# Rope attention on one core: maxima of two heads in 64-row tiles, weightings in two halves of queries per step

## What was changed

Maxima tiles come in pairs, one of each head of the pair. Each is a matmul over 48 rows (two of the query's three parts, all three of the key's) in place of 72: the even head's in array rows 0 to 47, the odd head's in rows 64 to 111, from new buffers QO and KO that two more loads per pair fill. The ring's order is made of 32 pairs per pass, one after each pair's scores, so that every tile of the ring has its turn in the same order for both engines. The weightings of a step are split: the first 256 queries of all four heads behind the first pair's maxima, the other 256 behind the second's. `mp` lies in rows of KO that the loads leave free.

```diff
--- before.py
+++ after.py
@@ -237,6 +237,8 @@
         buffers = dict(
             Q=sb("ra_q", [P, 2, GH, SEQ], BF16),
             K=sb("ra_k", [P, 2, GH, SEQ], BF16),
+            QO=sb("ra_qo", [P, 2, GH // 2, SEQ], BF16),
+            KO=sb("ra_ko", [P, 2, GH // 2, SEQ], BF16),
             VA=sb("ra_va", [P, 2, KT, GH, VW]),
             PR=sb("ra_p", [P, 2, GH, BT]),
         )
@@ -484,25 +486,41 @@
     STEPS = HALVES * KT
     PH = GH // 2
     TILES = PH * KT * HALVES
-    LOADS = PH * 2
-
-
-
-    LATE = 3
+    LOADS = PH * 2 + 2
+    HD2 = P // 2
+
+
+
+
+
+    MROWS = 2 * PARTS * DH
+    EVEN, ODD = slice(0, MROWS), slice(HD2, HD2 + MROWS)
+    LATE = 4
+
+    def pairs_of(uses):
+        return [list(uses[i:i + 2]) for i in range(0, len(uses), 2)]
+
     REST = [(1, c) for c in range(TILES // 2, TILES)]
     FIRST = [(0, c) for c in range(TILES)]
     BEGIN = [(1, c) for c in range(TILES // 2)]
+
+    HALF = pairs_of(REST + FIRST + BEGIN)
+    HALF[(TILES // 2 + LATE) // 2 - 1].append(("turn", 1))
+    HALF[(TILES // 2 + TILES + LATE) // 2 - 1].append(("turn", 0))
+    RING = [use for half in HALF for use in half]
+    assert len(HALF) == 2 * STEPS and [len(half) for half in HALF].count(2) == len(HALF) - 2
     PRO = FIRST + BEGIN[:LATE] + [("turn", 0)] + BEGIN[LATE:]
-    RING = REST + FIRST[:LATE] + [("turn", 1)] + FIRST[LATE:] + BEGIN[:LATE] + [("turn", 0)] + BEGIN[LATE:]
     assert len(RING) % 3 == 0
-    Q, K, VA, PR = (buffers[k] for k in ("Q", "K", "VA", "PR"))
+    Q, K, QO, KO, VA, PR = (buffers[k] for k in ("Q", "K", "QO", "KO", "VA", "PR"))
     vc = sb("ra_vc", [P, 2, KT, GH * DH])
     ot = sb("ra_ot", [P, 2, BT])
     mh = sb("ra_mh", [P, 2, PH * KT, HALVES])
     m = sb("ra_m", [P, 2, PH * KT])
     nm = sb("ra_nm", [PH * KT, P])
     nr = sb("ra_nr", [PH * KT, P])
-    mp = sb("ra_mp", [PH * KT, 2, 2, PARTS, P], BF16)
+
+    mp = KO[0:PH * KT, :, :, :].rearrange("p a b s -> p (a b s)")[:, 0:4 * PARTS * P].rearrange(
+        "p (a b w s) -> p a b w s", a=2, b=2, w=PARTS)
     s_qk = [[sem(f"ra_qk{p}_loaded{u}") for u in range(2)] for p in range(2)]
     s_mr = [[sem(f"ra_max_rows{p}_{u}") for u in range(2)] for p in range(2)]
     s_vl = [sem(f"ra_v_loaded{u}") for u in range(2)]
@@ -531,6 +549,11 @@
                         [0, PARTS], [SEQ, PARTS * DH], [1, SEQ]])).then_inc(s_qk[pair][u], 16)
                     sp.dma_start(Q[0:STK, u, j, :], bass.AP(q.tensor, q.offset, [
                         [SEQ, PARTS * DH], [0, PARTS], [1, SEQ]])).then_inc(s_qk[pair][u], 16)
+                k, q = KK[GH * n + PH * pair + 1, :, :, :], QQ[GH * n + PH * pair + 1, :, :, :]
+                sp.dma_start(KO[ODD, u, pair, :], bass.AP(k.tensor, k.offset, [
+                    [0, 2], [SEQ, PARTS * DH], [1, SEQ]])).then_inc(s_qk[pair][u], 16)
+                sp.dma_start(QO[ODD, u, pair, :], bass.AP(q.tensor, q.offset, [
+                    [SEQ, 2 * DH], [0, PARTS], [1, SEQ]])).then_inc(s_qk[pair][u], 16)
             def values(n, u):
                 sp.dma_start(vc[:, u, :, :], V[n].rearrange("(t p) c -> p t c", p=P)).then_inc(s_vl[u], 16)
@@ -593,9 +616,13 @@
                     pe.transpose(PS[0:PH * KT, 5 + place % 3, 0:P], m[:, use[1], :], IDN[:, :]).then_inc(s_tile, 1)
                 else:
                     pair, c = use
-                    j, t, h = PH * pair + c // (KT * HALVES), c // HALVES % KT, c % HALVES
-                    pe.matmul(PS[:, 5 + place % 3, :], Q[0:KMAX, u, j, t * P:(t + 1) * P],
-                              K[0:KMAX, u, j, h * BT:(h + 1) * BT], start=True, stop=True).then_inc(s_tile, 1)
+                    t, h, odd = c // (PH * HALVES), c // PH % HALVES, c % PH
+                    if odd:
+                        queries, keys = QO[ODD, u, pair, :], KO[ODD, u, pair, :]
+                    else:
+                        queries, keys = Q[EVEN, u, PH * pair, :], K[EVEN, u, PH * pair, :]
+                    pe.matmul(PS[:, 5 + place % 3, :], queries[:, t * P:(t + 1) * P], keys[:, h * BT:(h + 1) * BT],
+                              start=True, stop=True).then_inc(s_tile, 1)
             def scores(n, s, pair, u):
                 ub, step = behind(s, pair, u)
@@ -605,20 +632,22 @@
                                    Q[0:KROWS, ub, j, (step // KT) * BT:(step // KT + 1) * BT], start=True, stop=True)
                 mm.then_inc(s_st[pair], 1)
-            def weigh(s, u, pairs=(0, 1), start=None):
+            def weigh(s, u, part, pairs=(0, 1), start=None):
+
+                cols = slice(part * BT // 2, (part + 1) * BT // 2)
                 for pair in pairs:
                     ub, step = behind(s, pair, u)
                     for j in (PH * pair, PH * pair + 1):
-                        mm = pe.matmul(PS[VW * j:VW * (j + 1), 4, :], VA[:, ub, step % KT, j, :], PR[:, s % 2, j, :],
-                                       start=(s % KT == 0) if start is None else start, stop=(s % KT == KT - 1),
+                        mm = pe.matmul(PS[VW * j:VW * (j + 1), 4, cols], VA[:, ub, step % KT, j, :], PR[:, s % 2, j, cols],
+                                       start=part == 0 and (s % KT == 0 if start is None else start), stop=(s % KT == KT - 1),
                                        skip_group_check=True)
-                mm.then_inc(s_pv, 1)
-
-            def rings(n, u, it, done, quarters):
-
-                while done < len(RING) * quarters // (4 * STEPS):
-                    use = RING[done]
+                if part == 1:
+                    mm.then_inc(s_pv, 1)
+
+            def rings(n, u, it, done, half):
+
+                for use in HALF[half]:
                     if use in (FIRST[0], BEGIN[0]):
                         pe.wait_ge(s_qk[use[0]][1 - u], 16 * LOADS * (it + 1 + u))
                     ring(len(PRO) + len(RING) * n + done, len(PRO) + done, use,
@@ -635,7 +664,8 @@
             pe.wait_ge(project.s_set, project.SETS)
             pe.wait_ge(project.s_one, 16)
             pe.wait_ge(s_va, 1)
-            weigh(0, 1, start=True)
+            for part in range(2):
+                weigh(0, 1, part, start=True)
             for it in range(ITERS // 2):
                 for u in range(2):
                     n = 2 * it + u
@@ -646,21 +676,25 @@
                                 pe.wait_ge(s_mr[pair][u], 16 * PARTS * (it + 1))
                             scores(n, s, pair, u)
-                            done = rings(n, u, it, done, 4 * s + 2 + pair)
-                        if s % KT == 1:
-                            pe.wait_ge(s_of, 2 * n + s // KT + 1)
-                        if s == 1:
-                            pe.wait_ge(s_va, n + 1)
-                        weigh((s - 1) % STEPS, u if s else 1 - u)
-                        done = rings(n, u, it, done, 4 * s + 4)
+                            done = rings(n, u, it, done, 2 * s + pair)
+                            if pair == 0:
+                                if s % KT == 1:
+                                    pe.wait_ge(s_of, 2 * n + s // KT + 1)
+                                if s == 1:
+                                    pe.wait_ge(s_va, n + 1)
+
+                                pe.wait_ge(s_exp[1], STEPS * n + s)
+                            weigh((s - 1) % STEPS, u if s else 1 - u, pair)
             for s in range(KT):
                 scores(ITERS, s, 1, 0)
                 if s == 1:
                     pe.wait_ge(s_of, 2 * ITERS + 1)
-                weigh((s - 1) % STEPS, 0 if s else 1, (1,) if s else (0, 1))
+                for part in range(2):
+                    weigh((s - 1) % STEPS, 0 if s else 1, part, (1,) if s else (0, 1))
             pe.wait_ge(s_exp[1], STEPS * ITERS + KT)
-            weigh(KT - 1, 0, (1,))
+            for part in range(2):
+                weigh(KT - 1, 0, part, (1,))
         @block.scalar
         def _(act):
@@ -721,7 +755,8 @@
                                       ALU.subtract).then_inc(s_mp, 1)
                 else:
                     pair, c = use
-                    dve.tensor_reduce(mh[:, pair, c // HALVES, c % HALVES:c % HALVES + 1], PS[:, bank, :],
+                    t, h, odd = c // (PH * HALVES), c // PH % HALVES, c % PH
+                    dve.tensor_reduce(mh[:, pair, KT * odd + t, h:h + 1], PS[:, bank, :],
                                       AX.X, ALU.max).then_inc(s_max, 1)
                     if c == TILES - 1:
                         dve.wait_ge(s_max, number + 1)
```

## The computation

```python
def _L0_ffn_ref(src, ...):                     # called twice
    q = (src @ Wq).reshape(Bb, Tt, H, DH).transpose(0, 2, 1, 3)
    k = (src @ Wk_c @ Wk).reshape(Bb, Tt, H, DH).transpose(0, 2, 1, 3)
    v = (src @ Wv_c @ Wv).reshape(Bb, Tt, H, DH).transpose(0, 2, 1, 3)
    q = _apply_rope(q, sin, cos)
    k = _apply_rope(k, sin, cos)
    attn = jnp.einsum('bhqd,bhkd->bhqk', q, k) / np.sqrt(DH)
    attn = jax.nn.softmax(attn, axis=-1)
    sa = jnp.einsum('bhqk,bhkd->bhqd', attn, v)
    ...
x = x + 0.5 * _L0_ffn_ref(_layernorm(x), ...)
x = x + _L0_attn_ref(_layernorm(x), ...)       # linear attention
x = x + 0.5 * _L0_ffn_ref(_layernorm(x), ...)
x = x + 0.5 * _L1_ffn_ref(_layernorm(x), ...)
x = x + _L1_attn_ref(_layernorm(x), ...)       # causal attention
x = x + 0.5 * _L1_ffn_ref(_layernorm(x), ...)
```

## The kernel as it stood

| | before |
|---|---|
| median of 3 runs | 4359.01 us |
| profiled execution: time, span | 4364.21 us, 4362.4 us |
| mean granted TensorE clock | 0.934 |
| TensorE matmul busy | 3889.5 us (89%) |
| VectorE busy | 3131.0 us (72%) |
| ScalarE busy | 2039.5 us (47%) |
| L597 maxima matmuls, 2144 | 751.1 us busy |
| L604 score matmuls, 2080 | 622.7 us busy |
| L613 weighting matmuls, 4192 | 570.1 us busy |
| L724 VectorE maxima, 2144 | 1342.0 us busy, 681 ns each; idle before them 99.4 us, of it 90.2 us until L597 |
| L677 exponentials, 1040 | 1011.8 us busy, 1021 ns each |

### Its profile

One profiled execution on the slowest core, in us unless ns is written; L12 is line 12 of the kernel. 1 busy time (PEld: TensorE's weight loads), 2 busy tenths in 40 slices (PEclk: granted clock), 3 DMA queues, 4 the chain that ended last, 5 costly groups with the idle time before them and its releaser, 6 DMA issues. The chain is left out here.

```text
span 4362.4 us, 63827 instructions
## 1 busy us (share of the span) xinstructions
PE 3889.5 (89%) x23153; PEld 1780.7 (41%) x23153; DVE 3131.0 (72%) x6950; ACT 2039.5 (47%) x3038; POOL 1105.5 (25%) x944
## 2 busy tenths in 40 slices
PE   5999999968889869999999688676999999999876
PEld 2222222254444432222222544673444444444376
DVE  6999999926666679999999266665556555565476
ACT  2577777731144425777777311342444444444334
POOL 1000000000123110000000001563445554454466
PEclk8899999979989988999999799687999999999978
DMA  4111111120030032111111300440000000000045
GB/s 111 45 43 39 40 43 44 38 97 1 20 85 1 1 83 52 39 39 44 43 41 39 99 0 1 136 132 25 2 2 2 2 2 2 2 2 2 17 129 144
DMA packets 323362, 184.06 MB, mean 42 GB/s; under 512 B 169926, under 2 KB 283258, under 8 KB 323050
## 3 DMA queue, kind: packets, MB, share of 16 engines
q1 hardware_dynamic: 306698, 145.33, 12.6%
q0 software_dynamic: 14624, 34.37, 3.1%
q10 hardware_dynamic: 1728, 0.28, 0.0%
HBM read 109.91 MB, written 68.68 MB: 41 GB/s over the span
## 5 line engine op out<-in xcount | busy, mean ns | idle before, releaser
L724 DVE TENSOR_REDUCE ra_mh<-PS 128x1 f32<-128x512 f32 x2144 | 1342.0, 681 | 99.4 <-PE PS L597 90.2
L677 ACT ACTIVATE ra_p<-PS 128x1024 f32<-128x1024 f32 x1040 | 1011.8, 1021 | 476.5 <-PE PS L604 468.4
L597 PE MATMUL PS<-ra_k,ra_q 72*128 72x512 bf16 x2144 | 751.1, 392 | 15.2 <-DVE ra_mh L724 9.0
L604 PE MATMUL PS<-ra_q,ra_k 75*128 75x512 bf16 x2080 | 622.7, 380 | 1.7
L613 PE MATMUL PS<-ra_p,ra_va 128*32 128x512 f32 x4192 | 570.1, 608 | 0.3
L2203 ACT ACTIVATE ca_p<-PS 128x1024 f32<-128x1024 f32 (+3 forms) x384 | 311.1, 810 | 503.4 <-PE PS L2113 373.8
L2263 DVE TENSOR_REDUCE ca_mh<-PS 128x1 f32<-128x512 f32 (+3 forms) x768 | 388.2, 552 | 184.9 <-PE PS L2073 155.9
L597 PEld LDWEIGHTS PS<-ra_k,ra_q 72*128 72x128 bf16 x2144 | 202.0, 97 | 671.0 <-DVE ra_mh L724 503.5
L572 POOL DMA_DIRECT2D o_heads<-ra_ot x134 | 70.5, 531 | 1555.6 <-ACT ra_ot L683 1555.6
L2241 POOL TENSOR_TENSOR ca_s<-ca_s,ca_p 128x1024 f32<-128x1024 f32 (+3 forms) x256 | 411.1, 1606 | 210.6 <-ACT ca_p L2203 204.9
L2104 PE MATMUL PS<-ca_q,ca_k 64*128 64x512 f32 (+3 forms) x1536 | 340.9, 521 | 0.0
(11 more groups left out here) (270 smaller groups left out, 5440.3 us busy)
## 6 DMA issues: line engine op xcount, KB each, us to landing
ra_k<-k_parts SPq DMA_DIRECT2D x136, 144.0 KB
ra_q<-q_parts SPq DMA_DIRECT2D x136, 144.0 KB
o_heads<-ra_ot POOLq DMA_DIRECT2D x134, 128.0 KB, 2.8
ao_ot<-o_heads SPq DMA_DIRECT2D x16, 1024.0 KB, 5.1
f_xg<-expert_tokens SPq DMA_DIRECT2D x56, 256.0 KB, 4.4
expert_outputs<-f_yb SPq DMA_DIRECT2D x56, 256.0 KB, 2.4
expert_tokens<-X SPq DMA_DIRECT2D x28, 256.0 KB
q_parts<-rp_parts SPq DMA_DIRECT2D x48, 128.0 KB, 2.4
```

What stands on the lines that cost most here:

```text
L597: pe.matmul(PS[:, 5 + place % 3, :], Q[0:KMAX, u, j, t * P:(t + 1) * P], K[0:KMAX, u, j, h * BT:(h + 1) * BT], start=True, stop=True).then ...
L604: mm = pe.matmul(PS[:, j, :], K[0:KROWS, ub, j, (step % KT) * P:(step % KT + 1) * P], Q[0:KROWS, ub, j, (step // KT) * BT:(step // KT + 1) ...
L677: act.activation(PR[:, s % 2, PH * pair:PH * (pair + 1), :], PS[:, PH * pair:PH * (pair + 1), :], ACT.Exp, scale=float(DH) ** -0.5).then_i ...
L724: dve.tensor_reduce(mh[:, pair, c // HALVES, c % HALVES:c % HALVES + 1], PS[:, bank, :], AX.X, ALU.max).then_inc(s_max, 1)
```

## Timing with the edit

Slower: a run takes 2.1% more time than it did.

Ten executions of the changed kernel took 4459.49 us in the median (4419.32 to 4520.03), ten of the kernel before 4359.83 us (4353.77 to 4367.13). The medians are 2.3% apart. The ratio is 1.0211, interval 1.0174 to 1.0247; it leaves out the execution of 4520.03 us, which counts as a slow one. So the kernel is slower by about 2%. Two things are in these numbers: even the fastest changed execution is 60 us above the old median, and the times of the changed kernel spread over 100 us where the old ones spread over 13. On the whole, the longer an execution, the lower its mean granted TensorE clock: 0.935 at 4419.32 us, 0.925 at 4459.01 us, 0.910 at 4520.03 us.

A forecast was written before the change was run, and what follows sets the result against it. TensorE was taken to bound the rope steps: 2.84 - 0.44 + 0.26 = 2.66 us, plus 0 to 0.20 for unpriced shape changes, so 2.77 expected. Over 512 steps, 0.07 us each saves 36 us: 4323 us, range 4280 to 4375.

The forecast's parts named there:

- TensorE sets the step, and has no idle time: Rope attention steps: TensorE busy without a gap sets 2.84 us a step; VectorE would need 2.65, about 2.69 with hand-overs.
- Two maxima side by side take the time of one: Maxima pairs in rope steps: sharing the array takes 0.38 us instead of 0.60, saving 0.44 us a step.
- The split costs 0.26 us a step: Rope weightings: two halves take 1.16 us against 1.00 whole, plus 0.10 us for one more shape change.
- The change from full-array scores into 64-row tiles: Rope steps, twice each: a shape change not priced by a row, estimated at 0 to 0.20 us a step.
- Friction because a pair wants two of the three banks of the ring: Rope steps: some friction as a pair needs two of three banks free; no size given.
- The way that the prediction named to the slower side: Rope steps: array drains and pairs waiting for VectorE's second read give 2.90 us a step, 4390 us; slower had chance 0.19.
- the sum of 2.66 us: Rope step: 2.84 us, less 0.44 for shared maxima, plus 0.26 for split weightings, before the unpriced shape changes.

## Review

### Why the prediction was wrong

The forecast was 4323 us, from steps that shrink from 2.84 to 2.77 us. The kernel took 4459.49 us in the median against 4359.83 us, and the main cause is in three parts. The array time that sharing saves is paid back in full by changes of tile shape and by the split of the weightings: a steady step takes 2.86 us, before 2.84 us, where 2.77 us was forecast. Each turn of the maxima now costs TensorE 0.81 us where it cost about 0.2 us before; with the slightly longer steady steps a half pass takes 23.69 us in place of 22.88 us, and 64 of them make 52 us. And the granted clock stays at 0.50 for stretches at the start of the steps, at a price of about 155 us in the profiled execution and, by times and mean clocks, of about 40 us in the median one (clock 0.925 at 4459.01 us, 0.935 at 4419.32 us). From the forecast on, the sum is 4323 + 46 (512 steps longer by 0.09 us than forecast) + about 40 (turns) + about 40 (clock) + 8 (not traced) = 4457 us.

- **TensorE sets the step, and has no idle time: right.** It still has none in the steady steps after (298.80 busy of 300.00 us).
- **Two maxima side by side take the time of one: right.** Both start at 800.85 us and the array goes on 0.32 us later. With both put into the same 48 rows, a half step at the 1.2 GHz level took 2.94 us rather than 2.52 us.
- **The split costs 0.26 us a step: right.** With maxima over 72 rows one after the other and the split kept, a half step took 1.54 us, against 1.42 us before the change: 0.24 us a step.
- **The change from full-array scores into 64-row tiles costs between 0 and 0.20 us a step, taken in the middle: this term failed.** It costs its upper end, 0.22 us: scores to pair take 0.54 us for 0.43 us of columns, 0.11 us twice a step. With it the same sum gives 2.86 us, no gain. The Trainium skill, "TensorEngine Tiling (Array Packing)", section Key Properties, says that changing the tiling mode, and not just the tile, drains the TensorE. The trace agrees: 0.11 us is seen at each change from scores to pair and from pair to weighting, 0.32 us where the pair's columns take 0.21 us.
- **Friction because a pair wants two of the three banks of the ring: named, but not priced.** Before, the turn of 1.4 us on VectorE was nearly absorbed: tiles came one at a time, spread over the step, and turn to turn took 22.88 us. A pair wants two banks at about the same time, and TensorE, which works in order and has no slack, stood 0.11 and 0.49 us after each turn, besides 0.22 us for the transpose: 23.69 us. With VectorE's part of the turn cut from four chained operations to one, the 0.49 us vanished (31 us in 64 half passes) and the kernel became 38.7 us shorter, on shortest times. VectorE as a whole was never the limit (274.79 busy of 300.00 us). The way that the prediction named to the slower side, drains plus waits at 2.90 us a step and 4390 us, had these two mechanisms but was held for the less likely. Its sum does not come out as written: four more drains of 0.10 us on 2.66 us make 3.06 us. The measured step has two changes that the sum of 2.66 us left out, 0.22 us, and its waits lie at the turns and not in every step.
- **The granted clock: not considered.** In the profiled execution the steps began at 0.50 and stayed there until 344.6 us of the span in the first stage and 1955.7 us in the second, with TensorE busy throughout. From 136.4 us on the first stretch holds (344.6 - 136.4) / 2.52 = 83 half steps of 2.52 us, each 1.09 us longer than at 1.00: 90 us. The second, from 1783.1 us on, holds 68: 75 us. Together 165 us, close to the 155 us between this span (4572.9 us) and the shortest one (4417.5 us). Before the change the clock rose within some 6 us of the first steps. With tiles of 64 rows in place of 48, all else kept, the kernel took 4420.08 to 4423.71 us in four executions: that removes the spread and leaves the loss at full clock.
- **What holds the clock down is only bounded.** The long stretches came with 48 rows and the split, shared or not; with 72 rows, the split and no sharing (the whole second stage at 0.50, the first at 1.00); and, as far as times and mean clocks can tell, with 48 shared rows behind 32 dense matmuls put ahead of the steps (4448.69 to 4509.01 us). They were absent with 64 shared rows and the split, and with 48 shared rows and whole weightings (4493.35 to 4503.83 us). So neither the rows nor the split alone decides. The Trainium skill, "TensorE: Matmul & The Clock Gate", section What's actually happening, says that the default state is throttled and activity releases the throttle. This case's trace differs if activity is read as the profile's busy time: 177.00 of 177.00 us busy at 0.50. Which property of the stream matters was not found out.

Of the 60 us between the fastest changed execution (4419.32 us) and the old median, 8 (60 - 52) were not traced; the last steps of each stage, which the split changes too, are a candidate only.

### What to carry to other kernels

When TensorE sets the pace and its stream alternates between tile shapes, count every change of shape (0.11 us here) before counting what sharing the array saves: here 0.22 us saved per pair met 0.12 us of split and 0.11 us of a new change. If two matmuls are to share the array, both need their buffers free at once, so look at what the consumer does besides reading (here a turn of 1.4 us) and whether the ring is deep enough for it; a deeper ring was not tried here. And run a stream with narrower or shorter matmuls more than once and read the granted clock at its start: a kernel at full clock in one execution can spend 200 us at half clock in the next.

### What the runs showed of the hardware

- A TensorE that the profile shows busy without a gap stayed at the 1.2 GHz level for 208 us (changed kernel). With unshared 48-row maxima it did so for both whole rope stages (1360.00 of 1360.00 us busy at 0.50 from 140 to 1500 us): 5930.9 us against 4459.49 us, from one changed line, of which by estimate about 1300 us are the clock's.
- Thirty-two dense matmuls of 72 rows x 512 columns ahead of the steps ran at the 1.2 GHz level to their end, 13.84 us; the clock rose 3 to 4 us behind them, in the steps.
- The same instruction stream ran at 1.00 in one stage and at 0.50 in the other (72 rows, unshared, split weightings), and the kernel took 5161 to 5164 us in three executions and 5813 us in a fourth, at a mean clock of 0.700 against 0.803.
- The price of a change of shape is about the same at both levels: scores to pair took 0.54 us at 2.4 GHz (0.43 us of columns) and 0.97 us at 1.2 GHz (0.85 us of columns), so 0.11 and 0.12 us. It does not halve with the faster clock.
